# Hyperbolic attention: causal mask by GpSimd selects on the finished scores instead of TensorE mask products, with the minima moved in VectorE's order

## The diff under test

The mask products of `two_heads` and their two mask tiles are gone. GpSimd, which had little to do in this stage, now overwrites the columns above the diagonal in the finished scores with 1e30, by two selects a unit behind a new semaphore `h_causal`, and takes the next pair's inverse deviation within the same loop. The minima wait on `h_causal` instead of `h_sel`, and stand right before the subtraction in VectorE's list, behind the augmentation, the first add of logs and the second pick.

```diff
@@ -29,7 +29,7 @@
-FAR = 2.0e9
+FAR = 1.0e30
@@ -119,8 +119,6 @@
-        far_bf = sb("far_bf", [P, P], BF16)
-        minus_far_bf = sb("minus_far_bf", [P, P], BF16)
@@ -288,6 +286,7 @@
+        h_causal = sem("h_causal")
@@ -330,8 +329,6 @@
-                nc.vector.tensor_scalar(far_bf[:], w("mask_up"), FAR, None, ALU.mult)
-                nc.vector.tensor_scalar(minus_far_bf[:], w("mask_up"), -0.5 * FAR, None, ALU.mult)
@@ -1529,7 +1526,7 @@
-                    def two_heads(n, p, lhs, far, first, signal):
+                    def two_heads(n, p, lhs, first, signal):
 
@@ -1537,10 +1534,8 @@
                                 r = slice(32 * (2 * p + hh), 32 * (2 * p + hh) + 32)
-                                mm(bank(first + hh, i * P, i * P + (i + 1) * P), lhs[r, g, b * SEQ + i * P:b * SEQ + i * P + P],
-                                   h_KD[r, g, b * SEQ:b * SEQ + (i + 1) * P], start=(i == 0), stop=False, skip_group_check=True)
-                        for hh in range(2):
-                            last = mm(diagonals(first + hh), ident_bf[:], both_tiles(far), start=False, stop=True, skip_group_check=True)
+                                last = mm(bank(first + hh, i * P, i * P + (i + 1) * P), lhs[r, g, b * SEQ + i * P:b * SEQ + i * P + P],
+                                          h_KD[r, g, b * SEQ:b * SEQ + (i + 1) * P], start=(i == 0), stop=True, skip_group_check=True)
                         last.then_inc(signal, 1)
@@ -1559,7 +1554,7 @@
                                 pe.wait_ge(x_out, q)
-                        two_heads(n, p, h_QD, minus_far_bf, 0, h_dist)
+                        two_heads(n, p, h_QD, 0, h_dist)
 
@@ -1569,7 +1564,7 @@
                             pe.wait_ge(h_square, 2 * (n - 1) + p + 1)
-                        two_heads(n, p, h_QZ, far_bf, 2 + 2 * p, h_fact)
+                        two_heads(n, p, h_QZ, 2 + 2 * p, h_fact)
 
@@ -1911,7 +1906,7 @@
                         S, b, hs = h_S[n % 3], n % units // G, J * (n % G)
-                        dve.wait_ge(h_sel, n + 1)
+                        dve.wait_ge(h_causal, n + 1)
                         for i in range(2):
@@ -1946,7 +1941,6 @@
                         select(n - 1)
-                        minima(n - 1)
                         next_moments(n - 1)
@@ -1955,6 +1949,7 @@
                         normalise(sequence_done(n))
+                        minima(n - 1)
                         subtract(n - 1)
@@ -1970,8 +1965,16 @@
                     last.then_inc(h_rows, 1)
-                    for p in range(1, NPAIR):
-                        inverse_deviation(pool, p)
+
+                    for n in range(total):
+                        S = h_S[n % 3]
+                        pool.wait_ge(h_sel, n + 1)
+                        for first in (0, 2 * P):
+                            later = S[:, :, first:first + P]
+                            last = nc.gpsimd.affine_select(later, later, [[0, J], [-1, P]], ALU.is_ge, FAR, base=0, channel_multiplier=1)
+                        last.then_inc(h_causal, 1)
+                        if pair_at(n, 1) is not None and pair_at(n, 1) + 1 < NPAIR:
+                            inverse_deviation(pool, pair_at(n, 1) + 1)
 
```

## The program it belongs to

```python
qn = jnp.sum(q * q, axis=-1)
kn = jnp.sum(k * k, axis=-1)
qk = jnp.einsum('bhnd,bhmd->bhnm', q, k)
diff_sq = jnp.maximum(qn[..., :, None] - 2.0 * qk + kn[..., None, :], 0.0)
ed = jnp.sqrt(diff_sq + EPS)
ns = qn[..., :, None] + kn[..., None, :]
dist_taylor = ed * (1.0 + c * ns * 0.5 + c * c * ns * ns * 0.125)
dist_asymp = 0.693 + jnp.log(ed + EPS) + c * ns * 0.25
dist_standard = ed * jnp.sqrt(1.0 + c * ns)
dist = jnp.where(ed < 0.1, dist_taylor, jnp.where(ed > 2.0, dist_asymp, dist_standard))
scores = -beta * dist
scores = jnp.where(cm, scores, -jnp.inf)      # cm: lower triangle, with the diagonal
attn = jax.nn.softmax(scores, axis=-1)
return jnp.einsum('bhnm,bhmd->bhnd', attn, v)
```

## The kernel as it stood

| what | before |
|---|---|
| median of 3 runs | 2130.24 us (2129.65 to 2131.69) |
| the profiled execution's own time, and its span | 2133.86 us, 2132.1 us |
| busy: PE, PE weight loads, DVE, ACT, POOL | 84%, 59%, 68%, 48%, 23% |
| from 1560 to 1600 us (inside the stage), busy of 40 us: PE, DVE, ACT, POOL; granted clock | 34.17, 39.05, 38.67, 0.00 us; 0.77 |
| from 1720 to 1760 us (the stage's end and after), the same | 20.25, 16.81, 8.74, 8.28 us; 0.50 |
| from 1760 to 1800 us (behind the stage), the same | 36.29, 24.02, 9.27, 5.27 us; 0.54 |
| a GpSimd select in another stage (L1412), 128x256 f32 | 406 ns mean, x256 |

### One profiled run, no edit

The page is one execution under the profiler, slowest core; times in us unless marked ns, Lnnn a source line. Parts: engine busy times, 40 slices in busy tenths (PEclk is TensorE's granted clock), DMA queues, the critical chain, the costliest instruction groups (busy, mean ns, idle before and its releaser), DMA issues. The chain is left out here.

```text
span 2132.1 us, 32254 instructions
## 1 busy us (share of the span) xinstructions
PE 1792.4 (84%) x11744; PEld 1267.9 (59%) x11744; DVE 1454.8 (68%) x3033; ACT 1032.4 (48%) x1587; POOL 484.6 (23%) x560
## 2 busy tenths in 40 slices
PE   5799986799987675699979977877788859997999
PEld 4688875588863343366568843443444425664888
DVE  4455554455547897677556659999999956774665
ACT  3344423344423320154434448989999832544453
POOL 1122221222215641233323310000000012333332
PEclk9799998899987887599989977769776556998999
DMA  4000000000010000000000000000000000000000
GB/s 183 1 1 1 1 1 0 1 1 1 1 60 0 0 1 0 0 2 2 2 1 1 1 1 1 1 1 1 1 1 1 1 0 1 2 2 1 6 6 11
DMA packets 5098, 15.97 MB, mean 7 GB/s; under 512 B 208, under 2 KB 4304, under 8 KB 4432
## 3 DMA queue, kind: packets, MB, share of 16 engines
q1 hardware_dynamic: 4944, 13.91, 1.7%
HBM read 12.86 MB, written 1.05 MB: 7 GB/s over the span
## 5 line engine op out<-in xcount | busy, mean ns | idle before, releaser
L936 DVE TENSOR_TENSOR SCR<-SCR,PS 128x512 f32<-128x512 f32 x320 | 219.3, 686 | 309.3 <-ACT SCR L866 303.0
L866 ACT ACTIVATE SCR<-PS 128x512 f32<-128x512 f32 x320 | 190.6, 596 | 427.9 <-PE PS L798 417.7
L809 PEld LDWEIGHTS PS<-W,SCR 128*128 128x128 f32 (+1 forms) x2560 | 335.4, 192 | 27.8
L809 PE MATMUL PS<-W,SCR 128*128 128x128 f32 (+1 forms) x2560 | 337.2, 275 | 0.0
L1009 POOL TENSOR_TENSOR ROWS<-W,ROWS 128x704 fp32r<-128x704 f32 (+1 forms) x128 | 194.2, 1517 | 504.2 <-ACT ROWS L837 504.2
L796 PE MATMUL PS<-ROWS 128*128 128x512 f32 (+1 forms) x640 | 282.1, 441 | 6.7 <-DVE SCR L936 6.5
L798 PE MATMUL PS<-ROWS 128*128 128x512 f32 (+1 forms) x640 | 255.5, 399 | 0.0
L797 PE MATMUL PS<-ROWS 128*128 128x512 f32 (+1 forms) x640 | 255.1, 399 | 0.0
L479 POOL TENSOR_TENSOR rstd<-var,minus_half 128x2 f32<-128x2 f32 x96 | 65.7, 702 | 783.2 <-DVE var L462 783.0
L491 PE MATMUL PS<-SCR 128*32 128x256 f32 (+1 forms) x3072 | 188.3, 374 | 5.5 <-DVE YALL L1836 4.9
L1223 ACT ACTIVATE SCR<-PS 128x768 f32<-128x768 f32 x128 | 103.6, 810 | 94.0 <-PE PS L1125 94.0
(11 more groups left out here) (263 smaller groups left out, 3206.1 us busy)
## 6 DMA issues: line engine op xcount, KB each, us to landing
W<-in_w SPq DMA_DIRECT2D x1, 4418.0 KB, 16.0
W<-in_w SPq DMA_DIRECT2D x1, 3072.0 KB, 10.4
W<-in_w SPq DMA_DIRECT2D x1, 2106.0 KB, 19.5
W<-in_w SPq DMA_DIRECT2D x1, 1484.0 KB, 22.6
XALL<-in_x SPq DMA_DIRECT2D x4, 256.0 KB, 5.6
out<-XALL SPq DMA_DIRECT2D x4, 256.0 KB, 2.3
W<-in_w SPq DMA_DIRECT2D x1, 456.0 KB, 4.0
```

Of the source, the lines that this page charges most:

```text
L809: last = mm(bank(5 + ge % 2, t * D, t * D + D), m_hid[0:m, g % 3, t * P:t * P + P], w(pre + "_down", u * D, D, rows=m), start=(g % nch == ...
L866: A(m_sg[0:m, g % 3, :], PS[0:m, 1 + g % 2, :], ACT.Silu).then_inc(m_silu, 1)
L936: TT(m_hid[0:m, g % 3, :], m_sg[0:m, g % 3, :], PS[0:m, 3 + g % 2, :], ALU.mult).then_inc(m_h, 1)
```

## Expected

The prediction took VectorE's in-order list to bound the hyperbolic stage; 20 us for group steps plus 5 for plain steps minus 5 from TensorE gave 20 us more, so 2150 us, 8 times in 10 between 2133 and 2163.

## On the chip

The edit cost 1.3% of the run time.

The changed kernel took 2157.43 us in the median of 4 runs (2157.01 to 2159.68), the kernel before 2129.94 (4 runs, 2124.90 to 2131.69): a ratio of 1.0133, 95% interval 1.0118 to 1.0149. It is 27.5 us slower. All of it lies in the hyperbolic stage.

A forecast was written before the change was run, and what follows sets the result against it.

The forecast's parts named there:

- VectorE sets the stage's pace, nearly without a gap: Hyperbolic stage: VectorE runs almost without a gap, 14.90 us per group-preparing unit, its minima filling the wait for ScalarE.
- A step that prepares a group grows from 14.9 to 16.3 us: Hyperbolic stage, units preparing a group: a loop from ScalarE's roots through the augmentation adds 1.4 us, 14 times, about 20 us.
- A plain step, one that prepares no group, gets a gap of 0.7 us ahead of the second pick: Other units: VectorE idles 0.7 us for ScalarE's second square; 0.3 kept after slack, 16 times, 5 us.
- TensorE's shorter turns give 5 us back: Hyperbolic stage: without the mask products, about 2.7 us a unit, TensorE's shorter turns return some 5 us.
- GpSimd's selects are hidden: Hyperbolic stage: two added GpSimd selects a unit, estimated 0.75 us each, hidden behind an add and the copy.
- The way to the other side: Later stages: 87 us less TensorE work lifts its clock, waits inside the stage shrink; 2120 us, faster by over 0.2% 0.13.

## Review

### Why the prediction was right, and where it was off

The main cause of the 27.5 us is the place of the minima in VectorE's in-order list. In one step this list reads: the add of logs that opens the step (`add_logs`), the masks and the first pick of the next unit, the copy that ends the selection, the augmentation (in 14 of the 31 steps, which prepare a group), a first add of logs (`add_log`), the second pick, the subtraction, a second such add. Before, the minima stood behind the copy, and their 1.81 us ran while VectorE would otherwise have waited for ScalarE. Now VectorE waits there, and the minima stand behind the second pick, in series with all that ScalarE's next roots need. With the minima moved alone, and the masks still on TensorE, the kernel took 2154.05 us against 2131.22; with no masks in either kernel, the late place took 2160.79 us against 2129.97 for the early one.

Point by point:

- *VectorE sets the stage's pace, nearly without a gap.* Right that it had no gap: it was busy for 400.3 of 410 us before and for 375.6 of 410 after, with the same instructions in each step. But in the group steps ScalarE was nearly as full: in the step of 14.90 us it idled for 0.52 us and VectorE for 0.17. Two full lists interlocked there, and after the change each waits for the other: in the same 410 us VectorE 21.8 us for ScalarE's high parts (2.8 before), ScalarE 27.3 us for VectorE ahead of its roots (0.6 before).
- *A step that prepares a group grows from 14.9 to 16.3 us, by a loop from ScalarE's roots to the augmentation and from there through VectorE's list back to the roots; 14 of them cost 20 us.* The size was right: nine of the 14 take 16.2 us now, and all together took 18.8 us more. The gap ahead of the augmentation is 1.70 us in the trace. The path was not the one that binds, though. ScalarE's second square ends at the same moment as VectorE's add behind the augmentation. With that add moved into the gap the kernel still took 2155.55 us, and the wait turned up ahead of the second pick. With the minima moved ahead of that pick too it took 2143.54 us. What counts is what stands behind the second pick. That the path through the augmentation is just as long in the changed kernel was luck, and by it the term came out right.
- *A plain step, one that prepares no group, gets a gap of 0.7 us ahead of the second pick, of which 0.3 remains, 16 times, 5 us.* The gap is 0.71 us, but the part that remains was mis-sized: the commonest length of a plain step grew from 12.66 to 13.20 us, and all 17 together by 9.9 us. With the minima late in the plain steps alone, and the masks on TensorE, the kernel took 2138.99 us, 9.3 above the kernel before timed beside it (2129.74).
- *TensorE's shorter turns give 5 us back.* This term was wrong, and with the plain steps' term, which was too small by about as much, it makes the shortfall. With the mask products taken out and VectorE's order left as it was, the kernel took 2129.97 us against 2131.22, ratio 0.9995 (0.9986 to 1.0004). With the minima late the same removal even cost 6.7 us (2160.79 against 2154.05). TensorE's granted clock fell from 0.72 to 0.62 in the middle of the stage when the products went, and its remaining work ran longer: the transposes of the scores, 128x128, took 355 ns in the mean before, and 395 ns both without the products and in the changed kernel. The Trainium skill, in "TensorE: Matmul & The Clock Gate", section "What's actually happening", says that the gate between the clock's two levels of 1.2 and 2.4 GHz follows how busy TensorE has been. By that rule less work can mean a lower clock; the traces agree.
- *GpSimd's selects are hidden.* Right. They took 634 ns each (the estimate was 0.75 us), 1.22 us for two, and ended 1.1 us before the minima in a plain step. With the selects kept and the minima put back in their old place the selects are in the open: VectorE waited 1.40 us a step for them and the kernel took 2161.45 us. The Trainium skill, in "GPSIMD Engine Reference", section "Key points", warns of contention with VectorE instructions in a two-port mode or with two SBUF inputs. The first add of logs, which runs beside the selects in plain steps, has one input in PSUM and one in SBUF, so by that rule neither should slow down, unless the add ran in a two-port mode. The trace agrees: this add took 950 ns against 949 before, and the selects 634 ns in the mean, against 637 in the kernel with the minima put back, where VectorE idles beside them.
- *The way to the other side: less work of TensorE lifts its clock in the stages behind.* Nothing to speak of came of it. In the 80 us from 1720 us the clock stood at 0.50 and 0.54 before; 25 us later, where the changed kernel is about as far, it stood at 0.59 and 0.56. But from the stage's last add of logs to the end of the program it is 415.8 us after and 416.9 before, 1.1 us.

The sum was 20 + 5 - 5 = 20 us and 2150 us; by the traces it is 18.8 + 9.9 and nothing back, 28.7 us, where the medians give 27.5. The two traced executions lie 23.6 us apart (2133.86 and 2157.42): outside the steps the changed one is 5.1 us shorter, 4.0 of it ahead of the first add of logs. What made it shorter there is not shown.

What stays open: why taking the mask products away costs 6.7 us when the minima are late and nothing when they are early, and whether the 3 us between the changed kernel and the one with only the minima moved come from the clock; the intervals of these two overlap. With the first add and the minima both ahead of the second pick, some group steps take 16.2 us and others 15.35. In one of the longer steps ScalarE waits 0.77 us longer for TensorE's projections; whether the lower clock makes those late is not shown.

### What to carry to other kernels

When an instruction is moved away from a place in an in-order list, ask first what it was hiding there: lay the timeline of the engine that it waits on beside it, and see whether the next instruction was released only just in time. If so, the move can open a gap nearly as long as the instruction: 1.70 us for 1.81 us of minima here, and 0.71 us in the steps where the next instruction had slack. Then look for the loop between the two engines, and the last handover in it. Here work pulled ahead of the earlier wait only shifted the gap to the later one (2155.55 us for 2157.43), and the step became shorter once the minima no longer stood behind the last handover (2143.54 us). And work taken from an engine that does not set the pace may be worth nothing: the mask products, 60.4 us of TensorE's time in 410 us, gave about 1 us back, within the noise, and in the slower order cost 6.7.

### What the runs showed of the hardware that was not expected

Removing the mask products (bf16, 350 ns each, 8 a step) lowered TensorE's mean granted clock in the middle of the stage to 0.62, from 0.72 with the minima early and from 0.69 with the minima late: a larger share of the time at 1.2 GHz instead of 2.4. So the saving in TensorE's busy time was a good deal smaller than the products' own time: 330.2 us before and 314.6 after their removal in the same 410 us, where those products had taken 60.4 us. GpSimd's select over 128x512 values of f32 took 634 ns, against 406 ns over 128x256 in another stage: as an estimate from these two alone, about 180 ns fixed and 0.89 ns for each value of a partition.
